# Segment sums of graph edges from bf16 one-hots and three exact pieces instead of f32 operands

**Profile.** The page is one execution under the profiler, slowest core; times in us unless marked ns, Lnnn a source line. Parts: engine busy times, 40 slices in busy tenths (PEclk is TensorE's granted clock), DMA queues, the critical chain, the costliest instruction groups (busy, mean ns, idle before and its releaser), DMA issues.

```text
span 19173.3 us, 443234 instructions
## 1 busy us (share of the span) xinstructions
PE 14766.5 (77%) x125646; PEld 12385.2 (65%) x125647; DVE 13051.2 (68%) x45371; ACT 9302.5 (49%) x21561; POOL 7336.0 (38%) x7092
## 2 busy tenths in 40 slices
PE   5977777777745388888856688888886668888887
PEld 3666666666645266666646667777775667777776
DVE  6777777777711166666667777777777777777776
ACT  0177777777723155555523344444443334444444
POOL 0177777777777633333300022222220003222222
PEclk9977777777766655555558855555556875555555
DMA  1000000000089643333336632222224652222222
GB/s 54 1 2 2 2 2 2 2 2 2 2 300 344 208 136 128 129 129 127 128 95 231 229 99 79 78 78 78 78 75 136 234 205 78 78 77 77 78 79 70
DMA packets 878452, 1888.17 MB, mean 98 GB/s; under 512 B 257603, under 2 KB 660419, under 8 KB 752580
## 3 DMA queue, kind: packets, MB, share of 16 engines
q1 hardware_dynamic: 604356, 1465.28, 22.3%
q0 software_dynamic: 272384, 404.21, 8.1%
HBM read 1190.70 MB, written 678.26 MB: 97 GB/s over the span
## 4 chain that ended last, share of the span: by engine, by line
PE 45%; DVE 17%; issue 16%; POOL 8%; DMA 6%; DVEq 4%; ACT 3%; SPq 0%; POOLq 0%; ACTq 0%
PE bank L1805 19%; PE bank L1778 5%; PE bank L1737 5%; POOL arena L667 5%; DMA arena<-tail_one_hots 4%; PE bank L1756 4%; PE bank L1618 3%; POOL sorted_records L655 3%; DVE arena L1071 3%; ACT arena L807 2%; DVEq L1421 2%; DVE type_sum L1344 2%; DVE arena L1407 2%; DVE arena L1081 1%; PE bank L1689 1%
## 5 line engine op out<-in xcount | busy, mean ns | idle before, releaser
L681 POOL DMA_INDIRECT arena<-tail_rows,idx_c x2880 | 2900.8, 1007 | 9450.6 <-PE bank L1805 5793.5
L1805 PE MATMUL bank<-arena 128*128 128x65 f32 x23040 | 5636.1, 424 | 840.3 <-ACT arena L807 663.4
L1805 PEld LDWEIGHTS bank<-arena 128*128 128x128 f32 x23040 | 5139.7, 328 | 1745.4 <-issue 842.4
L807 ACT CAST arena<-arena 128x512 f32<-128x512 bf16 x2880 | 3176.6, 1103 | 3259.0 <-DVE arena L1407 3246.6
L655 POOL DMA_INDIRECT sorted_records<-arena x3232 | 3437.7, 1064 | 1867.4 <-issue 946.7
L1353 DVE CUSTOM_DVE_ANT_0 arena<-bank,arena 128x512 bf16<-128x512 f32 x2880 | 1990.9, 691 | 1982.1 <-PE bank L1778 1863.3
L1737 PE MATMUL bank<-arena 128*128 x34560 | 2118.1, 232 | 1225.1 <-DMA arena<-tail_one_hots 493.3
L1737 PEld LDWEIGHTS bank<-arena 128*128 128x128 bf16 x34560 | 2016.1, 114 | 1327.5 <-issue 1298.3
L722 ACT ACTIVATE arena<-arena 128x98 bf16<-128x98 bf16 x9696 | 2773.8, 373 | 0.0
L761 ACT COPY arena<-bank 128x256 f32<-128x256 f32 x2880 | 1075.1, 373 | 2266.6 <-PE bank L1737 2258.8
L1778 PE MATMUL bank<-lg_rows,pick 24*128 24x512 bf16 x2880 | 1731.5, 602 | 210.2 <-issue 202.4
(11 more groups left out here) (276 smaller groups left out, 17770.7 us busy)
## 6 DMA issues: line engine op xcount, KB each, us to landing
tail_rows<-arena SPq DMA_DIRECT2D x360, 1056.0 KB
arena<-tail_one_hots SPq DMA_DIRECT2D x240, 1024.0 KB, 7.2
arena<-head_one_hots SPq DMA_DIRECT2D x240, 1024.0 KB, 4.8
arena<-tail_lo_rows SPq DMA_DIRECT2D x120, 1024.0 KB
tail_one_hots<-arena SPq DMA_DIRECT2D x120, 1024.0 KB
arena<-head_lo_rows SPq DMA_DIRECT2D x120, 1024.0 KB, 6.8
head_one_hots<-arena SPq DMA_DIRECT2D x120, 1024.0 KB, 4.8
sorted_records<-arena POOLq DMA_INDIRECT x3232
```

Source lines behind the costliest of these rows:

```text
L681: g.indirect_dma_start(out=gin[u * CH + n], out_offset=None, in_=rows_d, in_offset=bass.IndirectOffsetOnAxis(ap=idx_c[u % 2][:, n:n + 1], ...
L807: a.copy(wide, hot[:, n % 2 * R:n % 2 * R + R, :]).then_inc(oex_ready, 1)
L1805: ins = t.matmul(banks[5 + n % 2][:, 0:W0], oex[n % 2 * R + r], gin[u * CH + n][:, r * W0:(r + 1) * W0], start=r == 0, stop=r == R - 1)
```

**Old kernel.**

- time, median of 3: 19195.07 us (19191.83 to 19196.07)
- profiled execution: 19175.01 us, span 19173.3 us
- TensorE matmul busy: 14766.5 us, 77%
- weight loads busy: 12385.2 us, 65%
- VectorE busy: 13051.2 us, 68%
- ScalarE busy: 9302.5 us, 49%
- GpSimd busy: 7336.0 us, 38%
- mean granted TensorE clock: 0.637
- share of TensorE in the chain that ended last: 45%, of which the f32 sums 19%

**Computes.**

```python
# layer 0: attention from edge weights, one pass over the edges
sq = segment_sum(w * w, src, N); ea = w / maximum(sqrt(sq), 1e-12)[src]
# plus a loop of weight 1 at each node
xn = h / maximum(norm(h), 1e-12); alpha = beta * ea
ex = exp(alpha - segment_max(alpha, src)[src]); a = ex / segment_sum(ex, src)[src]
out = (1 + eps) * xn + segment_sum(a[:, None] * xn[dst], src)
# layer 1: relational attention, two hops
for _ in range(2):
    e = sum((concat([emb[head], emb[tail]]) @ fc_w.T + fc_b) * relation_emb[type], -1)
    e = where(e > 0, e, 0.2 * e)
    ex = exp(e - segment_max(e, head)[head]); w = ex / segment_sum(ex, head)[head]
    emb = segment_sum(emb[tail] * w[:, None], head) + emb
    emb = emb / maximum(norm(emb), 1e-12)
```

**Modification.** The sums become bf16 matmuls. The weighted row is split into three bf16 pieces that add up to it exactly: the first is the upper half of each f32 word, read in place with a stride; the rest (row minus that) is formed by VectorE in f32, and its upper halves are the second piece; what then remains fits in bf16 and is formed by GpSimd, in program order between its gathers. Each group takes 12 matmuls of 65 columns. The weighting moves from VectorE to ScalarE, as four calls with a scale per partition, in place of the cast. VectorE builds the one-hot with the edge as the outer index, in pass 0 alone; SyncE saves it and loads it back in the hops. The split of the logits and of the running maxima into pieces also uses upper halves: two operations instead of four for each. The add of a group comes one step later.

```diff
--- before.py
+++ after.py
@@ -92,6 +92,7 @@
     hl_d = dram("head_lo_rows", (COLS, P), BF16)
     toht_d = dram("tail_one_hots", (CHUNKS * P, CH * R * P), BF16)
     hoht_d = dram("head_one_hots", (CHUNKS * P, CH * R * P), BF16)
+    eoh_d = dram("edge_one_hots", (QG // 2 * P, 2 * R * P), BF16)
     rows_d = dram("tail_rows", (QUADS, RW))
     xs0_d = dram("xn_pieces", (P, NT * 3 * D), BF16)
     xn_d = dram("xn_table", (TABLE, D))
@@ -250,8 +248,14 @@
         head_oh = ring(A_OT, RING, CHW // 2, BF16)
         head_raw = ring(A_HRAW, 2, CHW // 2, BF16)
         mask = ring(A_MASK, 4, R * P // 2, BF16)
-        oex = ring(A_OEX, 2 * R, P)
-        head_hot = ring(A_HOT, 2, R * P, BF16)
+        edge_oh = ring(A_HOT, 4, R * P, BF16)
+        row_rest = ring(A_REST, 2, R * W0)
+        row_third = ring(A_THIRD, 2, R * W0 // 2, BF16)
+
+        def upper(view):
+
+            return view.bitcast(BF16).rearrange("p (n two) -> p n two", two=2)[:, :, 1]
+
         junk_max = part(A_JUNK, R * P // 2, BF16)
         head_sel = part(A_SEL, CCOLS * RELS)
         head_toh = part(A_TOH, CCOLS * RELS // 2, BF16)
...
@@ -576,14 +583,26 @@
                             sp.dma_start(head_raw[u % 2], hl_d[bass.ds(m * CCOLS, CCOLS), :].rearrange("c p -> (c p)")
                                          .unsqueeze(0).to_broadcast([P, CHW])).then_inc(h_raw_in[u % 2], 16)
                         if not first(m, 1):
-                            sp.wait_ge(h_built, m)
-                            sp.dma_start(hoht_d[bass.ds((m - 1) * P, P), :], head_oh[(u - 1) % RING]).then_inc(
-                                h_oh_out[(u - 1) % RING], 16)
+                            sp.wait_ge(h_built, m if not last(m, CHUNKS + 1) else CHUNKS)
+                            if not last(m, CHUNKS + 1):
+                                sp.dma_start(hoht_d[bass.ds((m - 1) * P, P), :], head_oh[(u - 1) % RING]).then_inc(
+                                    h_oh_out[(u - 1) % RING], 16)
                     elif not last(m, CHUNKS):
                         if not first(m, RING):
                             sp.wait_ge(e_mm, CHUNKS * p + m - 3)
                         sp.dma_start(head_oh[u], hoht_d[bass.ds(m * P, P), :]).then_inc(h_oh_in[u], 16)
-                ring_loop(sp, one, 1 if p == 0 else 0)
+                    if not first(m, 3):
+
+                        for n in range(4):
+                            pair = (m - 3) * 4 + n
+                            rows = eoh_d[bass.ds(pair * P, P), :]
+                            if p == 0:
+                                sp.wait_ge(hot_ready, pair + 1)
+                                sp.dma_start(rows, edge_oh[n]).then_inc(eoh_out[n], 16)
+                            else:
+                                at_least(sp, g_mm, QG * p + CH * (m - 4) + 2 * n + 2 if not first(m, 4) else 0)
+                                sp.dma_start(edge_oh[n], rows).then_inc(eoh_in[n], 16)
+                ring_loop(sp, one, 3)
 
             tail_phase(0)
             for h in range(HALVES):
...
@@ -633,12 +653,11 @@
             link(g.memset(ones[:], 1.0))
             link(g.memset(zeros_bf, 0.0))
 
-            link(g.memset(pick[:], 1.0))
+            link(g.memset(pick[:], 0.0))
             picks = pick[:].rearrange("k (g h) -> k g h", h=P)
-            link(g.affine_select(out=picks, in_=picks, compare_op=ALU.is_ge, fill=0.0, base=0,
-                                 pattern=[[-3, CH], [0, P]], channel_multiplier=1))
-            link(g.affine_select(out=picks, in_=picks, compare_op=ALU.is_ge, fill=0.0, base=2,
-                                 pattern=[[3, CH], [0, P]], channel_multiplier=-1))
+            for n in range(3):
+                link(g.affine_select(out=picks, in_=picks, compare_op=ALU.not_equal, fill=1.0, base=-CH * n,
+                                     pattern=[[-1, CH], [0, P]], channel_multiplier=1))
             link(g.iota(iota_i, pattern=[[1, P], [0, GROUP]], base=0, channel_multiplier=0))
             link(g.iota(type_i, pattern=[[1, RELS], [0, CCOLS]], base=0, channel_multiplier=0))
             link(g.iota(col4_i[:, 0:1], pattern=[[0, 1]], base=0, channel_multiplier=1))
@@ -672,16 +691,33 @@
                 for u in range(2):
                     pool.wait_ge(t_out[u], 16 * TAIL_ROUNDS * (p + 1))
 
+                GB = QG * p
+
+                def third(m, n):
+
+                    at_least(pool, g_mm, GB + CH * m + n - 1 if not first(m, 1) or n > 1 else 0)
+                    pool.wait_ge(rest_ready, GB + CH * m + n + 1)
+                    g.tensor_tensor(row_third[n % 2], row_rest[n % 2], upper(row_rest[n % 2]),
+                                    ALU.subtract).then_inc(third_ready, 1)
+
                 def one(m, i, u):
-                    pool.wait_ge(idx_c_ready, (CHUNKS + 1) * p + m + 1)
-                    if not first(m, RING):
-                        pool.wait_ge(g_mm, QG * p + CH * (m - 3))
-                    pool.sem_inc(lot_begun, 1)
-                    for n in range(CH):
-                        g.indirect_dma_start(
-                            out=gin[u * CH + n], out_offset=None, in_=rows_d,
-                            in_offset=bass.IndirectOffsetOnAxis(ap=idx_c[u % 2][:, n:n + 1], axis=0)).then_inc(gathered[u], 16)
-                ring_loop(pool, one, 0)
+                    at = Places(m, i, u)
+                    for s in range(CH):
+                        lag, n = (3, s + 1) if s < 7 else (2, 0)
+                        if at.valid(lag):
+                            third(m - lag, n)
+                        if not at.valid(0):
+                            continue
+                        if s == 0:
+                            pool.wait_ge(idx_c_ready, (CHUNKS + 1) * p + m + 1)
+                            if not first(m, RING):
+                                pool.wait_ge(g_mm, GB + CH * (m - 3))
+                            pool.sem_inc(lot_begun, 1)
+                        for k in (s,) if s < CH - 2 else (CH - 2, CH - 1) if s == CH - 2 else ():
+                            g.indirect_dma_start(
+                                out=gin[u * CH + k], out_offset=None, in_=rows_d,
+                                in_offset=bass.IndirectOffsetOnAxis(ap=idx_c[u % 2][:, k:k + 1], axis=0)).then_inc(gathered[u], 16)
+                ring_loop(pool, one, 3)
             for p in range(3):
                 head_phase(p)
 
@@ -796,15 +832,14 @@
                         act.wait_ge(weighed, GB + CH * (m - 1))
                     a.activation(expo[u % 2][:], expo_in[u % 2][:], ACT.Exp).then_inc(ex_done, 1)
 
-                def widen(m, n):
-
-                    grp = CH * m + n
-                    if n % 2 == 0:
-                        act.wait_ge(hot_ready, GB // 2 + CH // 2 * m + n // 2 + 1)
-                    at_least(act, g_mm, GB + grp - 1 if not first(m, 1) or n > 1 else 0)
-                    hot = head_hot[n // 2 % 2].rearrange("p (c e) -> p e c", e=2 * R)
-                    wide = part(A_OEX + n % 2 * R * P, R * P).rearrange("p (e c) -> p e c", c=P)
-                    a.copy(wide, hot[:, n % 2 * R:n % 2 * R + R, :]).then_inc(oex_ready, 1)
+                def weigh(m, n, u):
+
+                    if n == 0:
+                        act.wait_ge(ex_done, CB + m + 1)
+                    for r in range(R):
+                        row = gin[u * CH + n][:, r * W0:(r + 1) * W0]
+                        ins = a.activation(row, row, ACT.Copy, scale=expo[u % 2][:, n * R + r:n * R + r + 1])
+                    ins.then_inc(weighed, 1)
 
                 def one(m, i, u):
                     at = Places(m, i, u)
@@ -821,7 +856,7 @@
                             exponentials(*at.chunk(2))
                         lag, n = (3, s + 2) if s < 6 else (2, s - 6)
                         if at.valid(lag):
-                            widen(m - lag, n)
+                            weigh(m - lag, n, at.ring(lag))
                 act.wait_ge(h_begin, p + 1)
                 ring_loop(act, one, 3)
 
...
@@ -1294,25 +1329,15 @@
                                         type_sum[:].rearrange("p (g r) -> p g r", r=R), at_tail, ALU.add).then_inc(lg_step, 1)
                         yield
                         dve.wait_ge(lg_step, lg_at(p, m, 1))
-                        v.scalar_tensor_tensor(lg[b][:], lg_in[:], LEAKY, lg_in[:], ALU.mult, ALU.max).then_inc(lg_step, 1)
+                        v.scalar_tensor_tensor(lg[b], lg_in[:], LEAKY, lg_in[:], ALU.mult, ALU.max).then_inc(lg_step, 1)
                         n = 2
                     yield
-                    p4 = lg_piece[:].rearrange("p (r g k) -> p g r k", g=CH, k=3)
-                    l3 = lg[b][:].rearrange("p (g r) -> p g r", r=R)
-                    r3 = lg_rest[:].rearrange("p (g r) -> p g r", r=R)
+                    rest, third = (lg3[b][:, k * CCOLS:(k + 1) * CCOLS] for k in (1, 2))
                     dve.wait_ge(lg_step, lg_at(p, m, n))
-                    if not first(m, 1):
```

(148 more changed lines are left out.)

**Predicted.** VectorE was to replace TensorE as the limit: 1.7 ms less over the hops' 240 chunks and 0.3 ms less in the first pass, summing to 17.2 ms; stated as 17,250 us, between 16,700 and 17,900.

**After the run.** New time over old: 0.9848, so faster.

The changed kernel takes 18906.43 us (median of 4 runs, 18890.36 to 18908.66) against 19195.57 us before: a ratio of 0.9848, 95% interval 0.9831 to 0.9865. It is faster by 1.5%, where 10% was forecast.

What follows compares the result with a forecast made beforehand.

Steps and rivals of the forecast that it cites:

- TensorE stops being the limit: Edge passes: a chunk's sums fall from 15.7 to about 6 us, leaving TensorE at about 15, no longer the limit.
- VectorE's work: VectorE, the next limit: 17.2 us a chunk in the hops, less a few small operations; 18.9 in the first pass.
- VectorE is 80 to 85% busy, so a chunk of the hops takes 20.8 us: In the hops, VectorE's busy share sets the chunk time: 7.1 us less a chunk, times 240 chunks, 1.7 ms.
- GpSimd has 17 us of work a chunk, close below VectorE, and so does not bind: GpSimd's gathers plus 260-wide subtractions, each estimated at twice VectorE's 0.42 us: 8 x 2.1 = 17 us a chunk.
- The risk named beside the forecast: GpSimd's subtraction takes 2.6 us beside VectorE, holding back gathers: 31 us a chunk, about 20.6 ms; chance of slower 0.05.
- The loads of the one-hots meet DMA engines that are 25% busy: In the hops, the added 1 MB of loads a chunk meets DMA engines 25% busy; no time was added for it.

**Why the forecast was wrong.**

The forecast was 17,250 us, between 16,700 and 17,900; measured were 18,906 us. The direction was right, the gain nearly seven times too large (1,946 against 289 us). The main cause: GpSimd forms the third piece in program order between its gathers, and TensorE waits for it. With that subtraction left out, the gathers issued in a burst, and the rest of the change kept, the kernel took 17,272 us, 1,634 us less. (A chunk is eight groups of 512 edges; each pass has 120 chunks, the first pass 120 and the two hops 240.)

**TensorE stops being the limit: right.** A chunk's f32 sums took 15.7 us. The bf16 sums were forecast at about 6 us and took 647.3/9336 = 69 ns each, 96 to a chunk, 6.7 us. TensorE's busy time a chunk in the hops fell from 25.0 to 16.3 us.

**VectorE's work: right.** Forecast were 17.2 us a chunk in the hops, measured are 17.3; in the first pass 18.9 forecast, 18.4 measured. There the one-hot with the edge as outer index went from 0.69 to 1.22 us, 0.53 us more where 0.4 was allowed without a measurement, four times a chunk. The rest of the pass's work shrank by more than was counted.

**VectorE is 80 to 85% busy, so a chunk of the hops takes 20.8 us: wrong, and this is the step that failed.** It is 67% busy in chunks of 25.8 us (hops), and 68% in chunks of 26.8 us (first pass, forecast 22 to 22.5). Without the third piece VectorE is 81 to 82% busy in chunks of 21.3 and 22.5 us, and with the third piece formed by VectorE itself 81 and 83%. So the share was sound where GpSimd only gathers, and left out one thing, GpSimd's double role. (The 22 to 22.5 us of the first pass stand for 84 to 86% busy, above the share that was stated; at 80 to 85% they would have been 22.2 to 23.6.)

**GpSimd has 17 us of work a chunk, close below VectorE, and so does not bind: the sum was too high, which is the safe side, and the question was wrong.** Its subtraction takes 0.63 us, less than the 0.84 estimated, and its busy time in a hop chunk is 12.9 us of 25.8. An engine that is half idle binds all the same, in a ring: the last two gathers of a chunk are issued behind the seventh subtraction, they land 4.1 to 6.4 us after the last issue, VectorE stands 4.1 us (first pass 5.8) at the logits for them, and GpSimd waits for VectorE's next subtraction before it gathers again. The risk named beside the forecast, a subtraction that holds back the gathers queued behind it, was this mechanism, but it was tied to a subtraction of 2.6 us and to GpSimd being full. It needs neither.

What the 1,634 us are made of, as far as runs show:
- The place of the gathers. With two of them behind each of the first four subtractions, VectorE's wait for them fell from 1,655 to 181 us in total and the kernel took 18,364 us, 542 us less. With only the eighth gather moved one subtraction later than in the change, it took 19,178 us, the time of the kernel before.
- The hand-off from VectorE to GpSimd to TensorE, once the gathers are early, with VectorE's longer operations beside GpSimd (below): the 1,092 us between 18,364 and 17,272 us. There the sums wait for a subtraction that stands behind two gathers, the next matmul that spreads the logits for the group maxima stands behind the sums, and VectorE's wait for these is 4.0 us a chunk in the hops, against 243.9/94 = 2.6 us without the third piece. VectorE's busy time is also longer, 17.88 against 17.14 us a chunk in the hops and 20.18 against 18.56 in the first pass. An estimate from these: 240 x 0.74 + 120 x 1.62 = some 370 us are longer operations, and the rest is waiting. No run parts the two.
- These two cannot be had one by one in GpSimd's program: a gather moved forward is a subtraction moved back. Another way was not tried: the second and the third piece have two buffers each, and whether more of them, or logits taken a step later, would loosen the ring stays open.

**The loads of the one-hots meet DMA engines that are 25% busy: right for the bandwidth, wrong for the latency.** The DMA share in the hops rose from 25 to 41%. Without the loads in the hops the last gather landed 2.1 to 2.6 us after its issue ended instead of 4.1 to 6.4, and the kernel took 18,297 us, 609 us less. With early gathers the same loads cost nothing: 18,364 us with them and 18,364 without. The forecast had put their effect at nothing. The Trainium skill, page "DMA: Bandwidth & Descriptors", section "Anatomy of one DMA — SWDGE (gpsimd) path", gives 2.0 us plus the bytes at 436 KB a microsecond for one such DMA; for the 135 KB of a gather that makes an estimate of 2.3 us. The kernel without loads agrees (2.1 to 2.6 us), the changed kernel, with the loads beside the gathers, does not.

**Moving the subtraction to VectorE is no way out.** With the third piece formed by VectorE and the gathers in a burst, the kernel took 19,119 us: VectorE then has 21.3 us of work a chunk in the hops and 23.1 in the first pass.

**What to carry to other kernels.**

Before an engine that issues transfers is given compute as well, write down its program for one step, and for each transfer the operation ahead of it, what that operation waits for, and when the transfer must have landed. If that chain closes into a ring, the step takes at least as long as the ring, however idle the engine is. Share of busy time answers only whether an engine has room. A load for which the DMA engines have time is only free where nothing waits for a small transfer beside it.

**What the runs showed of the hardware.**

Some of VectorE's small operations last until GpSimd's operation beside them ends. In the kernel with early gathers (timeline; start, duration, engine, line), a subtraction of 8 columns takes 0.55 us and ends at 17025.34, GpSimd's at 17025.31; the pair below ends at 17027.74 and 17027.69:

```profile
17024.68 0.63 POOL L700 TENSOR_TENSOR arena<-arena 128x260 bf16<-128x260 f32 x1
17024.79 0.55 DVE L1402 TENSOR_TENSOR run_max<-run_max 128x8 f32<-128x8 f32 x1
...
17025.47 0.96 POOL L717 DMA_INDIRECT arena<-tail_rows,idx_c  x1 [0.16 <-issue]
17026.01 0.15 DVE L1405 TENSOR_TENSOR run_max<-run_max 128x8 f32<-128x8 f32 x1
...
17026.74 0.95 POOL L717 DMA_INDIRECT arena<-tail_rows,idx_c  x1 [0.31 <-issue]
...
17027.17 0.57 DVE L1417 SCALAR_TENSOR_TENSOR fade_in<-fade_in,arena 128x8 f32<-128x8 f32 x1
```

From 16000 to 18000 us the operation of L1402 took 494 ns on the mean, and 169 ns in the changed kernel, where it seldom meets GpSimd. Not all of them are held: L1405 took 0.15 us in the middle of a gather (above), and in the changed kernel L1340, which starts 0.03 us after GpSimd's subtraction, took 0.19 us beside it:

```profile
17017.83 0.19 DVE L1340 TENSOR_TENSOR lg<-lg 128x32 f32<-128x32 f32 x1
```

It goes the other way too: in the changed kernel 16 of 33 gathers that started while VectorE's 260-wide subtraction ran took 1.13 to 1.14 us, and all 91 others 0.95 or 0.96 us (16800 to 17200 us). The Trainium skill, page "GPSIMD Engine Reference", section "Specifications", says that the two engines share their SBUF interfaces, with contention for VectorE's instructions with two SBUF inputs. L1402 and L1417 are such instructions and the trace agrees for them; L1340 is one too, and there it does not. In the first pass VectorE's busy time rose from 18.4 us a chunk to 20.2 when the gathers were moved forward: L1402 and L1405 went from 0.17 us to 0.63 and 0.57, L1417 from 0.17 to 0.28, and the four one-hots from 1.22 to 1.34 each, which is 1.5 of the 1.8 us.

A gather written by GpSimd is also sensitive to bulk loads of another queue: in the hops its landing took 4.1 to 6.4 us with the loads and 2.1 to 2.6 without, at 41 and 31% of the DMA engines' time. The share alone does not set it: in the first pass, at 48% and with other transfers, the last gather landed 3.6 to 4.5 us after its issue ended (11 chunks).
